# Cross-attention and channel-mix layer in split float32: the projection weights turned inside the projection stage, and the 513-column tile allocated last in the last stage

## Chip, cores and metric

The kernel runs on one core of one Trainium2 chip. The metric is the device time of one execution in microseconds (us); three runs of the kernel before gave 3161.43, 3162.45 and 3162.51, so the median is 3162.45 us. A change in the time of over 0.2% (6.3 us) is called faster or slower below.

## What is computed

The inputs are x (8, 1024, 512), a context ctx (8, 1024, 512), a mask that is all ones, seven 512 x 512 weight matrices (Wq, Wk, Wv, Wo, W_r, W_k, W_v) and two vectors of 512, all float32.

```python
def attention(q_in, mem, mask):                 # 16 heads of 32
    q = split_heads(q_in @ Wq.T)
    k = split_heads(mem @ Wk.T)
    v = split_heads(mem @ Wv.T)
    scores = where(mask, einsum('bhqd,bhkd->bhqk', q, k) / sqrt(32), -inf)
    out = einsum('bhqk,bhkd->bhqd', softmax(scores), v)
    return merge_heads(out) @ Wo.T

def channel_mix(x):                             # x_prev is x shifted by one row, zeros in front
    xr = mu_r * x + (1 - mu_r) * x_prev
    xk = mu_k * x + (1 - mu_k) * x_prev
    return sigmoid(xr @ W_r.T) * (relu(xk @ W_k.T) ** 2 @ W_v.T)

x = x + attention(layernorm(x), ctx, mask)
x = x + channel_mix(layernorm(x))
```

## The kernel before

Four programs run one after the other, each with its own barrier at the end. They are written by hand for each engine: what an engine does stands in its block in the order in which it does it, and semaphores are counted.

1. `prepare_weights` turns Wq, Wk and Wv. A weight matrix comes in as it lies in memory (`qkv_nat`, 1 MB, one DMA each, line 57), TensorE (PE) transposes it 128 x 128 at a time (line 103), four transposes to a PSUM bank and four banks to a matrix, ScalarE (ACT) copies the bank into a float32r tile, the high half (line 113), and VectorE (DVE) subtracts that from the bank, which gives the low half (line 121). Four banks are in turn use. VectorE also makes a row of mask values (line 126), and SyncE (SP) stores it four times and waits until it is stored (line 84 and after). GpSimd (POOL) makes the identity.
2. `project` makes q, k and v for 8 batches of 2 blocks of 512 rows, 16 stages in all. In each stage the block of x is normalised (lines 313 to 326 on VectorE, with one power on GpSimd at line 271), x and ctx are transposed (line 223, two banks `t_bank` in turn, a bank being free again when VectorE has made its low half at line 333), and each of q, k and v takes 4 groups of 12 matmuls with 512 columns (`products`, line 36: for each of four chunks the pairs low-high, high-low, high-high). The stage transposes two banks of ctx, does the first group of q, transposes the two other banks of ctx, does the other three groups of q and the four of k, transposes two banks of the next x, does one group of v, transposes the rest of the next x, and does three groups of v. On VectorE `moments_of` for the next block stands ahead of the low halves of q. Loads of x and ctx run a whole batch ahead (lines 181 and 185); q, k and v go to DRAM (lines 193 and 197).
3. `attend` is unrolled: 64 halves of 32 units, with scores, exponentials, maxima, sums and the product with v. The change doesn't touch it.
4. `finish` does, for each of 16 blocks, the product with Wk (line 36, tiles `xk`, `w1`), the output projection of the next block (`attention_out`: stationary operand `a_half`, moving operand `wo`), the product with Wr (`xr`, `w2`), the transposes of the next block (line 913), and the product with Wv (`kact`, `w3`), 48 matmuls each. The transposed block lies in `xT`, which has one column more than the block, for the row before: 513 columns in each of 4 chunks.

In the names of the profile an engine's output stands left of the arrow. For a matmul the moving operand comes first behind it and the stationary one second. The tiles `c_w` are the weight halves of the last stage, `c_v` and `c_a` its PSUM banks, `a_p` the PSUM banks of the projection stage, `a_t` its banks for transposes.

The tiles of a stage stand in SBUF in the order in which they are allocated, each start rounded up to 32 bytes within a partition. A weight, x or ctx tile takes 8192 bytes in each partition; `xT` of the last stage takes 4 x 513 x 4 = 8208 bytes, which rounds up to 8224 = 8192 + 32. In the built program, therefore, every tile of `finish` that is allocated before `xT` starts at a multiple of 64 bytes (`a_half` at 41600 and 49792), and every big one behind it 32 bytes past a multiple of 64 (`xk` at 105120 and 113312, the halves of `wo` at 162464 and 170656, those of `w1` at 178848 and 187040, of `w2` at 195232 and 203424). In `project` all tiles start at multiples of 64, and any two of them lie a multiple of 8192 bytes apart: the weight halves at 17024 to 57984, `xT` at 98944 and 107136, `cT` at 115328 and 123520.

The functions that the diff touches, and what calls them:

## Time and profile before

| What | Value |
|---|---|
| median of 3 runs | 3162.45 us (3161.43 to 3162.51) |
| time of the profiled execution | 3164.19 us |
| its span, from the first to the last instruction in the trace | 3162.4 us |
| PE busy | 3044.8 us, 96% |
| DVE, ACT, POOL busy | 2168.2, 1553.5, 1773.7 us |
| mean granted TensorE clock | 0.979 of full speed |
| weights prepared | 0 to about 20 us |
| projection | about 20 to 620 us |
| attention | about 622 to 2366 us |
| last stage | about 2367 us to the end |

The span is what the trace covers, and the profiled execution's own time is 1.8 us more; the median of the runs is 1.7 us below that. PE is the engine's matmul side and PEld its weight loads, which overlap with it. The granted clock is a share of the full 2.4 GHz; 0.50 is 1.2 GHz.

### The profile page before, as it was taken

To read this page: it belongs to the slowest core of one execution; us is meant where nothing else is said; L and a number is where in the kernel's file an instruction comes from. 1 tells how busy PE (TensorE), PEld (TensorE's weight loads), DVE (VectorE), ACT (ScalarE), POOL (GpSimd) and SP (SyncE) were. 2 spreads that over 40 slices of the span, in tenths; PEclk is the share of its full clock that TensorE was granted. 3 is DMA by queue.
4 is the path that set the end of the run, shared out by engine and by line. 5 is a ranking of instruction groups with operands and counts; after the bars stand their busy time and mean duration, and the time that the engine had idled before them with its cause. 6 is when DMAs were issued, how large, how long until landed. Compare 5 with 4: busy or idle time off the path is not lost. (4 is left out here: it accounts for less than half of the span.)

```text
span 3162.4 us, 46838 instructions
## 1 busy us (share of the span) xinstructions
PE 3044.8 (96%) x16048; PEld 2006.8 (63%) x16048; DVE 2168.2 (69%) x3801; ACT 1553.5 (49%) x2894; POOL 1773.7 (56%) x1353
## 2 busy tenths in 40 slices
PE   6999999779999999999999999999986999999998
PEld 5888888645555555555555555555534888888887
DVE  4544445377777777777777777777726777777875
ACT  2222222136666666666666666666653433433442
POOL 0000000039999999999999999999971222222120
PEclk8999999979999999999999999999987999999999
DMA  5655555353232323232323232323203233233221
GB/s 186 212 201 200 209 189 199 134 134 87 77 92 72 94 70 96 69 96 69 96 69 96 69 96 69 95 69 96 59 23 109 67 106 106 64 95 106 92 67 53
DMA packets 209966, 331.14 MB, mean 105 GB/s; under 512 B 40064, under 2 KB 74952, under 8 KB 209800
## 3 DMA queue, kind: packets, MB, share of 16 engines
q1 hardware_dynamic: 209800, 329.06, 34.8%
q8 instruction: 88, 1.44, 0.2%
q14 instruction: 78, 0.64, 0.1%
HBM read 209.20 MB, written 118.10 MB: 103 GB/s over the span
## 5 line engine op out<-in xcount | busy, mean ns | idle before, releaser
L682 DVE TENSOR_REDUCE b_part_max<-b_m 128x1 f32<-128x512 f32 x2048 | 1260.4, 679 | 411.4 <-PE b_m L597 411.3
L639 POOL TENSOR_TENSOR b_acc<-b_acc,b_prob 128x512 f32<-128x512 f32 x1024 | 1277.3, 1299 | 0.0
L668 ACT ACTIVATE b_prob<-b_score 128x512 f32<-128x512 f32 x2048 | 1039.0, 620 | 302.7 <-PE b_score L558 184.2
L558 PE MATMUL b_score<-b_q_stack,b_k_stack 99*128 99x512 f32 x2048 | 845.4, 418 | 14.5 <-DMA b_q_stack<-b_max_half 13.3
L597 PE MATMUL b_m<-b_k_stack,b_q_stack 97*128 97x512 f32 x2048 | 817.7, 408 | 23.6 <-DMA b_k_stack<-mask_rows 23.3
L558 PEld LDWEIGHTS b_score<-b_q_stack,b_k_stack 99*128 99x128 f32 x2048 | 386.1, 189 | 367.6 <-issue 211.7
L570 PE MATMUL b_out<-b_prob,b_v_in 128*32 128x512 f32 x4096 | 493.9, 600 | 1.0 <-ACT b_prob L668 1.0
L597 PEld LDWEIGHTS b_m<-b_k_stack,b_q_stack 97*128 97x128 f32 x2048 | 393.8, 192 | 117.8 <-DVE b_part_max L682 45.1
L639 POOL TENSOR_TENSOR b_acc<-b_prob 128x512 f32<-128x512 f32 x256 | 321.4, 1301 | 135.7 <-ACT b_prob L668 135.7
L271 POOL TENSOR_TENSOR a_rstd<-a_variance,a_power 128x4 f32<-128x4 f32 x16 | 16.2, 1012 | 519.1 <-DVE a_variance L321 519.1
L570 PEld LDWEIGHTS b_out<-b_prob,b_v_in 128*32 128x32 f32 x4096 | 107.0, 109 | 239.0 <-issue 175.8
L867 POOL TENSOR_TENSOR c_a_half<-c_a_in,c_a_half 128x2048 fp32r<-128x2048 f32 x15 | 73.4, 4890 | 251.0 <-ACT c_a_half L958 251.0
L36 PE MATMUL c_v<-c_w,c_a_half 128*128 128x512 f32 x768 | 184.5, 399 | 10.3 <-issue 10.3
L36 PE MATMUL c_a<-c_xk,c_w 128*128 128x512 f32 x768 | 180.4, 394 | 8.1 <-DVE c_xk L1086 5.7
L36 PE MATMUL a_p<-a_xT,qkv_w 128*128 128x512 f32 x768 | 182.9, 394 | 0.0
L36 PE MATMUL a_p<-qkv_w,a_cT 128*128 128x512 f32 x768 | 182.7, 394 | 0.0
L871 POOL TENSOR_TENSOR c_rstd<-c_variance,c_power 128x4 f32<-128x4 f32 x16 | 16.2, 1010 | 290.4 <-DVE c_variance L1061 290.4
L36 PE MATMUL c_v<-c_w,c_kact 128*128 128x512 f32 x768 | 178.6, 391 | 0.0
L36 PE MATMUL a_p<-a_cT,qkv_w 128*128 128x512 f32 x768 | 176.8, 389 | 0.0
L36 PE MATMUL c_a<-c_w,c_xr 128*128 128x512 f32 x768 | 176.7, 389 | 0.0
L36 PEld LDWEIGHTS c_v<-c_w,c_a_half 128*128 128x128 f32 x768 | 145.2, 190 | 45.8 <-issue 10.5
L36 PEld LDWEIGHTS c_a<-c_xk,c_w 128*128 128x128 f32 x768 | 146.3, 191 | 39.7 <-issue 6.1
(92 smaller groups left out, 2804.1 us busy)
## 6 DMA issues: line engine op xcount, KB each, us to landing
b_q_stack<-q_half SPq DMA_DIRECT2D x192, 256.0 KB, 4.5
b_k_stack<-k_half SPq DMA_DIRECT2D x384, 128.0 KB
q_half<-a_q_out SPq DMA_DIRECT2D x32, 1024.0 KB, 5.9
k_half<-a_k_out SPq DMA_DIRECT2D x32, 1024.0 KB, 5.4
a_x_in<-in_x_dram SPq DMA_DIRECT2D x16, 1024.0 KB, 7.5
a_c_in<-in_ctx_dram SPq DMA_DIRECT2D x16, 1024.0 KB, 5.4
v_rows<-a_v_out SPq DMA_DIRECT2D x64, 256.0 KB, 2.9
b_v_in<-v_rows SPq DMA_DIRECT2D x32, 512.0 KB, 6.7
```

Source lines behind the costliest of these rows:

```text
L36: last = nc.tensor.matmul(out, stat(s, c), mov(m, c), start=n == 0, stop=n == 3 * C - 1)
L271: nc.gpsimd.tensor_tensor(rstd[:], variance[:], power[:], ALU.pow).then_inc(rstd_made, 1)
L558: nc.tensor.matmul(score[place(n, u) % RING][:], k_stack[p][:, h, kc * P:(kc + 1) * P], q_stack[p][:, n % 2, h, :], start=True, stop=True) ...
L570: last = nc.tensor.matmul(out_bank[h * DH:(h + 1) * DH, :], v_in[p][:, kc, h * DH:(h + 1) * DH], prob[kc][:, h, :], tile_position=(0, h * DH),
L597: last = nc.tensor.matmul(bank[:], q_stack[p][0:STACK, t % 2, h, qt * P:(qt + 1) * P], k_stack[p][0:STACK, h, j * BLK:(j + 1) * BLK], star ...
L639: nc.gpsimd.tensor_tensor(total[:, h, :], prob[0][:, h, :] if kc == 1 else total[:, h, :], prob[kc][:, h, :], ALU.add).then_inc(pool_added, 1)
L668: nc.scalar.activation(prob[kc][:, h, :], score[place(n, u) % RING][:], ACT.Exp).then_inc(read_out, 1)
L682: nc.vector.tensor_reduce(part_max[t % 2][:, col, j:j + 1], bank[:], mybir.AxisListType.X, ALU.max).then_inc(m_free, 1)
L867: nc.gpsimd.tensor_tensor(a_half[1][:], a_in[:], a_half[0][:].bitcast(F32), ALU.subtract).then_inc(a_low, 1)
L871: nc.gpsimd.tensor_tensor(rstd[:], variance[:], power[:], ALU.pow).then_inc(rstd_made, 1)
```

## The change

`prepare_weights` is gone, and so is its barrier. `project` takes the weights and the mask. Its tiles now stand in this order: three `nat` tiles, the six weight halves, the two mask tiles (1024 and 4096 bytes), then the x and ctx tiles and the rest as before. SyncE loads the first block of x, then Wq, then the first block of ctx, then Wk, Wv, the mask, and the second blocks. The weights are transposed in the two banks `t_bank`, Wq ahead of the first x, Wk between groups 1 and 4 of q and Wv between the first groups of k, according to the table `BETWEEN` (after the group with this number: which matrix, which banks). The first two stages stand ahead of the loop, which now starts at 1; `turns` and `weight_turns` count the uses of `t_bank` for the semaphores. The stores of the mask rows are waited for at the end of `project`. In `finish` the tile `xT` is allocated last.

With this the built program has, in `project`, the weight halves at 41600 to 90752, `xT` at 128640 and 136832, `cT` at 145024 and 153216, all multiples of 64. In `finish` the big tiles that stood behind `xT` are 8224 bytes lower and start at multiples of 64 (`xk` 96896 and 105088, `wo` 154240 and 162432, `w1` 170624 and 178816, `w2` 187008 and 195200), and `a_half` stays; `xT` starts at 220128.

```diff
+        nat = [sb(f"nat{k}", [P, C, D]) for k in range(3)]
+        w = [[sb(f"w{k}_{s}", [P, C, D], F32R) for s in range(2)] for k in range(3)]
+        mask_in = sb("mask_in", [B, L], U8)
+        mask_row = sb("mask_row", [B, L], F32R)
         x_in = [sb(f"x_in{j}", [P, TT, D]) for j in range(NB)]
...
+        BETWEEN = {1: (1, range(2)), 2: (1, range(2, C)), C: (2, range(2)), C + 1: (2, range(2, C))}
...
-            for j in range(NB):
-                load_x(0, j)
-                load_c(0, j)
...
+            load_x(0, 0)
+            load_w(0)
+            load_c(0, 0)
+            load_w(1)
+            load_w(2)
+            sp.dma_start(mask_in[:], mask.rearrange("b x y k -> (b x y) k")).then_inc(mask_loaded, 16)
+            load_x(0, 1)
+            load_c(0, 1)
+            sp.wait_ge(mask_made, 1)
+            for g in range(G):
+                sp.dma_start(mask_rows.rearrange("(b g) k -> g b k", g=G)[g], mask_row[:].bitcast(F32)
+                             ).then_inc(mask_stored, 16)
...
         @block.tensor
         def _(pe):
+            def turn_w(k, banks):
+                if 0 in banks:
+                    pe.wait_ge(w_loaded[k], 16)
+                for c in banks:
+                    pe.wait_ge(t_free, weight_turns(k) + c + 1)
+                    for o in range(C):
+                        last = nc.tensor.transpose(t_bank[c % 2][:, o * P:(o + 1) * P],
+                                                   nat[k][:, o, c * P:(c + 1) * P], ident[:])
+                    last.then_inc(w_turned, 1)
...
                         if first + o == 0:
                             turn_c(i, j, range(2, C))
+                        if begin and first + o in BETWEEN:
+                            turn_w(*BETWEEN[first + o])
+                if begin:
+                    pe.wait_ge(t_free, weight_turns(2) + C + 2)
...
+            pe.wait_ge(identity_made, 2)
+            turn_w(0, range(C))
             turn_x(0, 0, range(C))
-            with pe.Fori(0, B - 1) as i:
+            stage(0, 0, (0, 1), begin=True)
+            stage(0, 1, (1, 0))
+            with pe.Fori(1, B - 1) as i:
...
             moments_of(0, 0)
             normalise(0, 0)
+            weight_low(0, range(C))
             split_low(0, 0, 0, xT)
-            with dve.Fori(0, B - 1) as i:
+            dve.wait_ge(mask_loaded, 16)
+            nc.vector.tensor_scalar(mask_row[:], mask_in[:], MASKED, -MASKED, ALU.mult, ALU.add).then_inc(mask_made, 1)
+            stage(0, 0, (0, 1), begin=True)
+            stage(0, 1, (1, 0))
+            with dve.Fori(1, B - 1) as i:
...
         xn = sb("xn", [P, TT, D])
-        xT = sb("xT", [P, C, 1 + BLK])
         part = [sb(f"part{c}", [P, BLK]) for c in range(3)]
...
         rstd = sb("rstd", [P, TT])
+        xT = sb("xT", [P, C, 1 + BLK])
```

SP's queue at the start of the program, before (`qkv_nat0` to `2` are Wq, Wk and Wv as loaded):

```order
L57 DMA qkv_nat0<-in_L0_xattn_Wq_dram 128x4x512
L57 DMA qkv_nat1<-in_L0_xattn_Wk_dram 128x4x512
L57 DMA qkv_nat2<-in_L0_xattn_Wv_dram 128x4x512
L81 DMA mask_in<-in_mask_Bx1x1xS2_bf1_dram 8x1024
L84 DMA mask_rows<-mask_row 8x1024 x4
L64 UNCONDITIONAL_BRANCH
L178 UNCONDITIONAL_BRANCH
L181 DMA a_x_in0<-in_x_dram 128x4x512
L185 DMA a_c_in0<-in_ctx_1024_dram 128x4x512
L181 DMA a_x_in1<-in_x_dram 128x4x512
L185 DMA a_c_in1<-in_ctx_1024_dram 128x4x512
```

and now:

```order
L131 DMA a_x_in0<-in_x_dram 128x4x512
L151 DMA a_nat0<-in_L0_xattn_Wq_dram 128x4x512
L135 DMA a_c_in0<-in_ctx_1024_dram 128x4x512
L151 DMA a_nat1<-in_L0_xattn_Wk_dram 128x4x512
L151 DMA a_nat2<-in_L0_xattn_Wv_dram 128x4x512
L158 DMA a_mask_in<-in_mask_Bx1x1xS2_bf1_dram 8x1024
L131 DMA a_x_in1<-in_x_dram 128x4x512
L135 DMA a_c_in1<-in_ctx_1024_dram 128x4x512
L163 DMA mask_rows<-a_mask_row 8x1024 x4
```

The first x is the first of eight loads of 1 MB or less instead of the first behind a stored mask; the second x is the sixth load of 1 MB.

VectorE's order in the first stage of the changed kernel, behind the first normalisation (`a_w1_1` is the low half of Wk, `a_w2_1` that of Wv), in shortened names:

```order
L324 TENSOR_TENSOR a_xT<-a_t,a_xT 128x512 x4
L360 TENSOR_SCALAR a_mask_row<-a_mask_in 8x1024
L324 TENSOR_TENSOR a_cT<-a_t,a_cT 128x512 x4
L304 BN_STATS a_stats<-a_x_in 128x6 x4
L309 BN_AGGR a_moments<-a_stats 128x2 x4
L312 TENSOR_SCALAR a_variance<-a_moments 128x4
L341 SCALAR_TENSOR_TENSOR a_q_out<-a_p,a_q_out 128x512 x2
L330 TENSOR_TENSOR a_w_1<-a_t,a_w_0 128x512 x2
L341 SCALAR_TENSOR_TENSOR a_q_out<-a_p,a_q_out 128x512
L330 TENSOR_TENSOR a_w_1<-a_t,a_w_0 128x512 x2
L341 SCALAR_TENSOR_TENSOR a_q_out<-a_p,a_q_out 128x512
```

Before, the four rows of `a_q_out` stood directly behind the three of the statistics, and the twelve subtractions for the weights stood at the very start; four of them now stand ahead of those for `a_xT`, and the first two of Wk's stand behind the statistics of the next block.

## Rows read from the trace of the kernel before

**Rows 1.** The page: span, PE's busy share and its granted clock in 40 slices
```profile
span 3162.4 us, 46838 instructions
...
PE   6999999779999999999999999999986999999998
...
PEclk8999999979999999999999999999987999999999
```

**Rows 2.** The chain that ended last, from 2560 us on, shares by line
```profile
by line: PE c_v L36 47.1%; PE c_a L36 47.0%; PE c_t L913 2.3%; ACT c_xT L964 1.2%; issue 0.9%; DVE o_nat L1135 0.3%; ACTq L963 0.1%; DVE o_nat L1132 0.1%; DVEq L721 0.1%; ACT o_nat L988 0.1%
```

**Rows 3.** Timeline 0 to 40 us (start, length, engine, line, operation, count, idle before)
```profile
0.76 0.46 SPq L57 DMA_DIRECT2D qkv_nat<-in_L_xattn_Wq_dram  x1
...
1.26 0.50 SPq L57 DMA_DIRECT2D qkv_nat<-in_L_xattn_Wk_dram  x1
...
6.47 7.86 PE L103 MATMUL qkv_bank<-ident,qkv_nat 128*128 128x128 f32 x48 [6.47 <-DMA qkv_nat<-in_L_xattn_Wq_dram]
...
15.92 0.67 DVE L126 TENSOR_SCALAR mask_row<-mask_in 8x1024 fp32r<-8x1024 uint8 x1
...
20.75 0.41 SPq L181 DMA_DIRECT2D a_x_in<-in_x_dram  x1
...
26.05 2.47 DVE L313 BATCH_NORM_STATS2 a_stats<-a_x_in 128x6 f32<-128x512 f32 x4 [9.46 <-DMA a_x_in<-in_x_dram]
...
32.37 1.97 PE L223 MATMUL a_t<-ident,a_x_in 128*128 128x128 f32 x8 [18.04 <-DVE a_x_in L326]
...
34.90 1.92 PE L223 MATMUL a_t<-ident,a_x_in 128*128 128x128 f32 x8 [0.56 <-DVE a_xT L333]
...
38.64 3.01 PE L36 MATMUL a_p<-a_xT,qkv_w 128*128 128x512 f32 x12
```

**Rows 4.** DMA issues: count, KB each, us from issue to landing
```profile
qkv_nat<-in_L_xattn_Wq_dram SPq DMA_DIRECT2D x1, 1024.0 KB, 5.6
qkv_nat<-in_L_xattn_Wk_dram SPq DMA_DIRECT2D x1, 1024.0 KB, 7.8
```

**Rows 5.** PE alone, 6 to 9 us
```profile
6.47 2.79 PE L103 MATMUL qkv_bank<-ident,qkv_nat 128*128 128x128 f32 x12 [6.47 <-DMA qkv_nat<-in_L_xattn_Wq_dram]
```

**Rows 6.** Windows: PE, PEld, DVE, ACT, POOL busy, then granted clock, DMA share, GB/s
```profile
6.40:9.00 2.60, 2.53 (x12) 2.56 (x13) 0.69 (x1) 1.16 (x2) 0.00 (x0) 1.00 1.03 392
...
32.40:36.60 4.20, 3.64 (x16) 2.96 (x16) 1.38 (x2) 1.75 (x3) 0.00 (x0) 0.50 0.27 100
36.60:40.00 3.40, 2.65 (x16) 1.99 (x15) 2.52 (x4) 1.83 (x4) 0.00 (x0) 1.00 0.00 0
```

**Rows 7.** Timeline 60 to 98 us, PE's rows of one stage
```profile
74.12 1.04 PE L223 MATMUL a_t<-ident,a_c_in 128*128 128x128 f32 x8
...
74.92 3.01 PE L36 MATMUL a_p<-a_xT,qkv_w 128*128 128x512 f32 x12
...
86.82 11.05 PE L36 MATMUL a_p<-a_cT,qkv_w 128*128 128x512 f32 x48
...
97.70 1.04 PE L223 MATMUL a_t<-ident,a_x_in 128*128 128x128 f32 x8
```

**Rows 8.** Timeline 42 to 49 us, DVE's rows in the first stage
```profile
42.76 1.29 DVE L333 TENSOR_TENSOR a_cT<-a_t,a_cT 128x512 fp32r<-128x512 f32 x2 [2.51 <-ACT a_cT L282]
...
43.96 2.46 DVE L313 BATCH_NORM_STATS2 a_stats<-a_x_in 128x6 f32<-128x512 f32 x4
...
47.10 1.29 DVE L344 SCALAR_TENSOR_TENSOR a_q_out<-a_p,a_q_out 128x512 fp32r<-128x512 f32 x2
```

**Rows 9.** Timeline of PE in the last stage, 2567 to 2601 us
```profile
2567.20 11.05 PE L36 MATMUL c_a<-c_xk,c_w 128*128 128x512 f32 x48
2578.09 11.35 PE L36 MATMUL c_v<-c_w,c_a_half 128*128 128x512 f32 x48
...
2589.28 11.04 PE L36 MATMUL c_a<-c_w,c_xr 128*128 128x512 f32 x48
2600.16 1.03 PE L913 MATMUL c_t<-ident,c_xn 128*128 128x128 f32 x8
```

More of the change, by code:

```diff
@@ L173, in project, with turns, weight_turns @@
         block = ctx.enter_context(nc.Block())
+        def turns(i, j, before):
+            weights_before = C if isinstance(i, int) and i == 0 and j == 0 else 3 * C
+            return (NB * i + j) * 2 * C + (weights_before + before)
+        def weight_turns(k):
+            return 0 if k == 0 else 2 * C + k * C
         @block.sync
@@ L282, in split_high, with weight_high, stage @@
                     nc.scalar.activation(dst[:, c, :], t_bank[c % 2][:], ACT.Copy).then_inc(turned_high, 1)
-            def stage(i, j, ahead):
+            def weight_high(k, banks):
+                for c in banks:
+                    act.wait_ge(w_turned, k * C + c + 1)
+                    nc.scalar.activation(w[k][0][:, c, :], t_bank[c % 2][:], ACT.Copy).then_inc(turned_high, 1)
+            def stage(i, j, ahead, begin=False):
                 n = NB * i + j
```

110 lines of the change are left out of this document (34 added, 76 removed).

## The prediction

> **What bounds the kernel.** The page first: PE is busy in nearly every slice; only the first slice (6 tenths), the one around 600 us and those around 2350 us fall off [rows 1]. The chain of waits of the last stage is PE to 94%, its two product lines [rows 2]; so there a matmul that gets shorter shortens the kernel one for one, and VectorE, ScalarE and GpSimd work beside it. Two stretches matter: the start, where PE does little before its first product at 38.64 us [rows 3], and PE's pace in the last stage [rows 9].
>
> In the start the reader is to see a chain in series: weights landed at 6.4, turned by 14.3, mask row at 15.9, barrier, first x asked for at 20.75, its statistics at 26.05, its first transpose at 32.37, first product at 38.64 [rows 3]. PE has nothing but 7.9 us of weight transposes in the first 32 us.
>
> **Part 1, the start.** I follow the first product, and call its time T; T is 38.64 before.
>
> The first x is now the first load. Wq, issued at 0.76, landed 5.6 us later [rows 3, 4], so x lands at 6.4. From statistics to the first transpose took 32.37 - 26.05 = 6.3 us [rows 3], so the normalised x stands at 12.7. Wq is the second load; the second of the equal loads before landed 1.26 + 7.8 = 9.1 us in [rows 3, 4], so a MB takes 2.7 us where loads queue up. So PE can turn two banks of Wq at 9.1, but VectorE, whose order puts the normalisation first, frees the first bank only at 12.7 + 0.7 = 13.4. From 13.5 on PE, ScalarE and VectorE work in the two-bank rhythm of the x transposes: 34.90 - 32.37 = 2.5 us for a pair of banks [rows 3]. Ahead of the product stand the second pair of Wq and then the same x work that took 38.64 - 32.37 = 6.3 us. T = 13.5 + 2.5 + 6.3 = 22.3.
>
> The rhythm of those rows is one at the lower clock: the granted clock is 0.50 from 32.4 to 36.6 us, with nothing on PE before, and 1.00 behind that [rows 6]. At the higher clock four transposes take 0.5 instead of 0.9 us (1.04 us for eight against 1.97 [rows 7, 3]), so each of three pairs would be 0.4 us shorter, and T = 21.0. PE's work starts earlier than its continuous part, at 9.1, so the clock may rise a pair sooner: I take T = 22.0, with 21.0 and 22.3 as ends. The lead is 38.6 - 22.0 = 16.6 us.
>
> One row speaks for the lower end: the granted clock reads 1.00 from 6.4 to 9.0 [rows 6], yet 12 transposes take 2.79 us there, which is the slow pace [rows 5]. The Trainium skill (TensorE: Matmul & The Clock Gate, Part 1: The HAM clock gate) says that the throttled state is the default and activity releases it. By that rule the changed kernel turns its first banks at 1.2 GHz whatever the row says, and T stays near 22.3; by the row alone it would be 21.0.
>
> What is paid back: Wk and Wv are turned between products, four breaks of two banks in the first stage. In a stage of today one such break stands inside the four groups of q: 86.82 - 74.92 = 11.90 us for 48 matmuls, against 97.70 - 86.82 = 10.88 for the 48 of k without one [rows 7]; 1.02 us a break, 4.1 for four. The transposes of Wq and x ahead of T are in T already.
>
> Waits inside the first stage: VectorE has the statistics of the next block ahead of the low halves of q. Before, ctx's last two low halves came at T + 4.1, the statistics at T + 5.3, the first low half of q at T + 8.5 [rows 8]. Now the low halves of Wk's first pair follow two of q (1.3 us each pair [rows 8]), so the two banks are free at T + 10.4 and T + 11.1. PE wants them after three groups and two breaks, 3 x 2.72 + 2 x 1.02 = T + 10.2, and 0.4 later: a wait of some 0.5 us in all, between 0 and 0.9. The pairs behind it have more room: VectorE has the next block's normalisation and one low half of k ahead of Wv's first pair, PE a group and a break more. The mask row (0.67 [rows 3]) stands behind the low halves of x, so it delays ctx's, not T, and PE's first group of 3.0 us [rows 7] covers that.
>
> Queues: the second x is the sixth MB, so it lands near 6.4 + 5 x 2.7 = 19.9, and VectorE asks for it at T + 5.3 = 27. SP waits for the mask row before its four stores and its loop; nothing of its loop is wanted before the row is made, at about 23. The stores, which stand between the mask row and the first x on the path today, go beside the products; they and the removed barrier are inside the lead.
>
> Sum of part 1: 16.6 - 4.1 - 0.5 = **12.0 us saved**, ends 11.2 (T = 22.3, wait 0.4 longer) and 13.5. The later stages move as they are; the loop's two unrolled stages do the same work.
>
> **Part 2, xT last.** In the last stage 48 matmuls from start to start take 10.89 (`xk` with `w1`), 11.19 (`a_half` with `wo`) and 10.88 us (`xr` with `w2`) [rows 9]. The granted clock is in its top tenth in every slice there [rows 1], and the slow 48 have the same shapes and no gap in them. What sets them apart in the program is where their tiles lie: `a_half` at a multiple of 64 bytes, `wo` 32 past one, while every other pair is alike in this. In the projection, where all lie at multiples of 64, 48 take 10.88 as well [rows 7]. After the change all do. If that is the cause, 0.30 us go in each of the 15 passes of the loop that show it: **4.5 us saved**. If it isn't, 0, and the ends of this term are 4.7 (the pass outside the loop too) and the loss in the third rival. VectorE's and ScalarE's tiles move too, but they hold about 2% of the chain there [rows 2]; I cost them at nothing, and PE covers them.
>
> A rule speaks against this term. The Trainium skill (SBUF — State Buffer, Who interferes with whom) says that PE and ACT never wait on anyone, and lists two independent read ports for PE, one for the moving operand and one for weight loads. By that rule addresses would leave the pace alone, and part 2 would be 0. It doesn't explain the 11.19; I let the row decide, and keep the rule as the first rival.
>
> **Sum.** 12.0 + 4.5 = 16.5. Against the profiled span: 3162.4 - 16.5 = 3145.9, so an own time of 3147.7. The median of the runs is 1.7 below the profiled execution's: 3162.45 - 16.5 = **3146.0 us**. Chance 0.60, own range 3144.0 to 3147.5.
>
> **Rivals.**
> 1. The 11.19 has another cause (the tile that GpSimd has just written, or the place in the loop). For it: the rule above, and that only one pair of tiles shows it. Against: it begins with the first matmul of the 48 and ends with the last. Then only part 1 is left: 3162.45 - 12.0 = 3150.5, from 3149.0 to 3151.3. Chance 0.28.
> 2. The change doesn't get its lead: the second x lands late, behind Wk and Wv, and holds VectorE's queue, with q's low halves and Wk's behind it. It decides from a landing at 27 us on, 7 us later than worked out, and costs one for one; 5 us more would leave about 3151. Or the loads of Wq and ctx slow x's. Chance 0.05.
> 3. It gets slower. What counts isn't the 32 bytes but the distance of the two tiles: every quick pair today is a multiple of 8192 bytes apart, the slow one 6176 over it. The mask tiles now push the projection's x and ctx tiles to 5120 over a multiple of 8192 from the weights, and `wo` stays 6144 over from `a_half`. Then all 16 x 144 = 2304 matmuls of the projection take 0.30/48 = 6.25 ns more each, 14.4 us, and part 2 brings nothing: 3162.45 - 12.0 + 14.4 = 3164.9. It decides from 5.2 ns a matmul on, where it eats the lead. Against it: within a pair of tiles the slices already differ by 0 to 1536 bytes, over a chunk's end by 2048, without a trace in the pace. Chance 0.07.
>
> **How the numbers follow.** From 3143.5 to 3151.5 lie nearly all of the forecast and the first rival and a part of the second: 0.8 and a little more, less what I may have missed in T. A change of 0.2% is 6.3 us, about what a measurement here can tell from none. The forecast and the first rival are both faster by more than that, with most of the second: 0.91. The third rival ends within 0.2%, on the slow side: same 0.07. Slower by over 0.2% needs a mechanism that isn't here: 0.02.
>
> **What would show it.** First product at 21 to 22.3 us; second stage's first ctx transposes near 22.0 + 35.5 + 4.6 = 62 instead of 74.1; PE gap of about 0.5 us before Wk's second pair; the projection's last product 12 us earlier; the 48 matmuls of `a_half` with `wo` at 10.9. Wrong: a T beyond 23, a wait of VectorE for the second x, an 11.19 that stays, or a q group slower than 2.72 in the projection.

## The result, and the profile after

The changed kernel takes 3142.82 us (median of 4 runs, 3141.69 to 3144.09) beside 3162.01 of the kernel before (4 runs, 3161.43 to 3162.51): a ratio of 0.9939, 95% interval 0.9922 to 0.9957. That is 19.2 us (0.6%) less and faster, where 16.5 us were forecast; the time is 0.7 us below the lower end of the range, 3143.5. The profiled execution took 3143.51 us, with a span of 3141.7.

The page of the changed kernel, the lines that answer to [rows 1]:

```profile
span 3141.7 us, 46798 instructions
...
PE   8999999789999999999999999999986999999998
...
PEclk9999999879999999999999999999987999999999
```

PE's first slice has gone from 6 tenths to 8. The timeline of PE in the changed kernel, from the first transpose of Wq to the end of the first stage (start, length, engine, line, operation, count, idle time before), answers to [rows 3, 7]:

```profile
9.04 1.94 PE L187 MATMUL a_t<-ident,a_nat 128*128 128x128 f32 x8 [9.04 <-DMA a_nat<-in_L_xattn_Wq_dram]
13.17 1.97 PE L187 MATMUL a_t<-ident,a_nat 128*128 128x128 f32 x8 [2.19 <-DVE a_w L330]
15.79 1.94 PE L195 MATMUL a_t<-ident,a_x_in 128*128 128x128 f32 x8 [0.65 <-DVE a_w L330]
...
20.91 1.94 PE L195 MATMUL a_t<-ident,a_c_in 128*128 128x128 f32 x8 [0.65 <-DVE a_xT L324]
22.50 4.27 PE L36 MATMUL a_p<-a_xT,a_w 128*128 128x512 f32 x12
...
27.40 3.00 PE L36 MATMUL a_p<-a_xT,a_w 128*128 128x512 f32 x12
30.23 1.03 PE L187 MATMUL a_t<-ident,a_nat 128*128 128x128 f32 x8
31.02 2.98 PE L36 MATMUL a_p<-a_xT,a_w 128*128 128x512 f32 x12
34.11 1.26 PE L187 MATMUL a_t<-ident,a_nat 128*128 128x128 f32 x8
35.12 3.01 PE L36 MATMUL a_p<-a_xT,a_w 128*128 128x512 f32 x12
37.97 2.89 PE L36 MATMUL a_p<-a_cT,a_w 128*128 128x512 f32 x12
40.70 1.03 PE L187 MATMUL a_t<-ident,a_nat 128*128 128x128 f32 x8
41.48 2.99 PE L36 MATMUL a_p<-a_cT,a_w 128*128 128x512 f32 x12
44.31 1.04 PE L187 MATMUL a_t<-ident,a_nat 128*128 128x128 f32 x8
45.10 5.73 PE L36 MATMUL a_p<-a_cT,a_w 128*128 128x512 f32 x24
...
63.38 1.03 PE L195 MATMUL a_t<-ident,a_c_in 128*128 128x128 f32 x8
```

The reader is to see three things. The first product is at 22.50 us instead of 38.64. Eight transposes still take 1.94 to 1.97 us up to that point, twice the 1.04 of later ones, and the first product's 12 matmuls take 4.27 us instead of 3.01: the clock rose only inside them. Between products the breaks are short: from product to product over a break are 3.62 us (27.40 to 31.02, and 41.48 to 45.10) and 3.51 (37.97 to 41.48), against 2.73 for a product's 12 matmuls up to the break (37.97 to 40.70). The break with Wk's second pair takes 4.10 (31.02 to 35.12). The second stage's first transposes are at 63.38 instead of 74.12, 10.7 us earlier.

PE in the last stage of the changed kernel, the same view:

```profile
2458.71 11.04 PE L36 MATMUL c_a<-c_xk,c_w 128*128 128x512 f32 x48
2469.59 11.04 PE L36 MATMUL c_v<-c_w,c_a_half 128*128 128x512 f32 x48
2480.47 4.70 PE L36 MATMUL c_a<-c_w,c_xr 128*128 128x512 f32 x20
```

The 48 of `a_half` with `wo` now take 10.88 us from start to start (2480.47 - 2469.59) like all others, instead of 11.19 [rows 9].

**Where the 20.7 us between the two profiled spans are.** Two marks cut each trace into three stretches: GpSimd's memset that opens the attention stage, and the last stage's first transposes on PE. They stand in these rows of the changed kernel:

```profile
612.28 3.54 POOL L630 MEMSET b_prob<- 2x2048 f32 x2 [66.90 <-POOLq L66]
...
2351.92 5.91 PE L893 MATMUL c_v<-ident,o_nat 128*128 128x128 f32 x32 [6.43 <-PEq L377]
```

Before, they are at 622.95 and 2367.87. So 10.7 us came up to the first mark, 5.3 us between the marks (1744.9 to 1739.6), and 4.7 us behind the second (794.5 to 789.8). The middle stretch is the attention stage, in which the change alters nothing; the forecast had nothing for it. Either the change does something there, or its length differs from one execution to the next. That, and whether 10.7 or the 12.0 forecast is the worth of part 1, is what the experiments had to tell.

### The profile page after: what moved, and what is told of

Its sections match the earlier page's. It is cut to its first block and busy times, and to the rows that moved or that the text cites. A ratio compares the mean times of both kernels' runs of the same rounds, so it can differ in the third digit from the quotient of the medians.

```text
span 3141.7 us, 46798 instructions
## 1 busy us (share of the span) xinstructions
PE 3039.7 (97%) x16048; PEld 2007.1 (64%) x16048; DVE 2167.1 (69%) x3801; ACT 1553.1 (49%) x2894; POOL 1772.7 (56%) x1353
## 5 line engine op out<-in xcount | busy, mean ns | idle before, releaser
L562 PE MATMUL b_score<-b_q_stack,b_k_stack 99*128 99x512 f32 x2048 | 843.7, 417 | 14.5 <-DMA b_q_stack<-b_max_half 13.4
L36 PE MATMUL a_p<-a_xT,a_w 128*128 128x512 f32 x768 | 184.8, 396 | 0.0
L36 PE MATMUL a_p<-a_w,a_cT 128*128 128x512 f32 x768 | 182.7, 394 | 0.0
L36 PE MATMUL a_p<-a_cT,a_w 128*128 128x512 f32 x768 | 177.3, 389 | 0.0
```

The lines of the kernel that those rows point to most:

```text
L36: last = nc.tensor.matmul(out, stat(s, c), mov(m, c), start=n == 0, stop=n == 3 * C - 1)
L562: nc.tensor.matmul(score[place(n, u) % RING][:], k_stack[p][:, h, kc * P:(kc + 1) * P], q_stack[p][:, n % 2, h, :], start=True, stop=True) ...
```

## The experiments

Each gain below is taken from the medians of runs on one chip, beside runs of the kernel before. The diffs are against the changed kernel unless the text says otherwise; `...` marks lines left out.

**The half with xT alone.** The kernel before, with the one tile allocated last:

```diff
         xn = sb("xn", [P, TT, D])
-        xT = sb("xT", [P, C, 1 + BLK])
...
         rstd = sb("rstd", [P, TT])
+        xT = sb("xT", [P, C, 1 + BLK])
```

> The kernel before with one edit: xT of the last stage allocated last; the start is as before. Theory A (a matmul is slowed by 0.30/48 us when its moving and its stationary tile lie 32 bytes apart modulo 64): the 48 matmuls of a_half with wo go from 11.19 to 10.88 us in each of 15 passes, 4.6 us in all, the kernel 4.6 us faster, ratio 0.9985. Rival B (that pace has another cause and went by chance): no change. On the 4 us that the changed kernel gained beyond the forecast, all of it in the attention stage: theory C (it is the state that the attention starts in, its phase against the clock's steps, which differs from one execution to the next): the attention stage, from its first matmul to its last, comes out anywhere within 3 us of the 1720.6 us of before. Theory D (it comes with the earlier start) : as before within 0.5 us.

Measured: 3157.24 us (11 runs, 3154.28 to 3159.74) beside 3161.80 (27 runs): 4.6 us less, ratio 0.9985 (0.9976 to 0.9994). The last stage's row reads

```profile
2485.84 11.04 PE L36 MATMUL c_v<-c_w,c_a_half 128*128 128x512 f32 x48
```

in place of 11.35. The place of the tiles is the cause of the 11.19, and not the data's producer or the place in the loop: both stayed.

**The half with the weights alone.** The changed kernel with `xT` back in its old place:

```diff
         xn = sb("xn", [P, TT, D])
+        xT = sb("xT", [P, C, 1 + BLK])
...
         rstd = sb("rstd", [P, TT])
-        xT = sb("xT", [P, C, 1 + BLK])
```

> The changed kernel with one edit: xT of the last stage back in its old place. Theory A: 48 matmuls of a_half with wo take 11.19 us again, and the kernel is 4.6 us slower than the changed one, about 3147.4, ratio 0.9954 to before. Rival B: it equals the changed kernel. The start should read as in the changed kernel: first product at 22.5 us, second stage's first ctx transposes at 63.4, the end of the projection 10.7 us earlier than before. Theory C lets the attention stage differ from the changed kernel's by up to 3 us; theory D has it within 0.5 us of the changed kernel's.

Measured: 3149.59 us (5 runs, 3148.02 to 3151.72): 12.2 us less, ratio 0.9965 (0.9951 to 0.9978). The slow 48 are back (11.19 us from start to start). The halves make 16.8 us, and the whole had 19.2.

**Both operands 32 bytes off.** Against the kernel before, one pad of 32 bytes ahead of `a_in` and `a_half` and one behind `xT`, so that both tiles lie at 32 past a multiple of 64:

```diff
+        sb("pad", [P, 8])
         a_in = sb("a_in", [P, G, BLK])
         a_half = [sb(f"a_half{s}", [P, G, BLK], F32R) for s in range(2)]
...
         xT = sb("xT", [P, C, 1 + BLK])
+        sb("pad2", [P, 8])
```

> The kernel before with a tile of 32 bytes ahead of a_in and another behind xT in the last stage, so that a_half lies 32 bytes past a multiple of 64 like wo and all the other weight tiles; xT keeps its place in the order. Theory A in its relative form (only the difference of the two tiles modulo 64 counts): the 48 matmuls of a_half with wo take 10.88 us, the kernel is 4.6 us faster. Its absolute form (a tile has to lie at a multiple of 64 to be quick, or wo does): they stay at 11.19 and the time is as before.

Measured: 3158.86 us (10 runs, 3157.64 to 3160.00), 2.9 us less, ratio 0.9992 (0.9983 to 1.0002), so by the medians alone it can't be told from no change. The row in question is neither the slow nor the quick one:

```profile
2473.41 11.04 PE L36 MATMUL c_a<-c_xk,c_w 128*128 128x512 f32 x48
2484.29 11.15 PE L36 MATMUL c_v<-c_w,c_a_half 128*128 128x512 f32 x48
2495.28 6.05 PE L36 MATMUL c_a<-c_w,c_xr 128*128 128x512 f32 x26
```

10.99 us from start to start, where one form of the expectation had 10.88 and the other 11.19: both missed. With the two pads the tiles are 64 bytes past a multiple of 256 apart (41632 and 162528), where before they were 32 past one (41600 and 162464). `a_half` and `wo` have both moved, so this run alone doesn't tell distance from place; the kernel of its own below does.

**The projection's tiles 32 bytes off.** One line in the changed kernel:

```diff
+        sb("pad", [P, 8])
         x_in = [sb(f"x_in{j}", [P, TT, D]) for j in range(NB)]
```

> The changed kernel with a tile of 32 bytes between the mask row and x_in in the projection, so that every x and ctx tile lies 32 bytes past a multiple of 64 and the weight halves at multiples of 64. Theory A: all 16 x 144 product matmuls there slow from 0.2267 to about 0.233 us; 48 of k take 11.19 instead of 10.88 us; of q and v the first 12 behind the transposes are at that pace already, so about 0.23 us each is added there: 16 x (0.30 + 2 x 0.23) = 12 us slower than the changed kernel, 3155. Rival B: as the changed kernel.

Measured: 3156.22 us (10 runs, 3151.99 to 3159.96), ratio 0.9984 (0.9974 to 0.9993): this one line takes 13.4 us back from the 3142.8 of the changed kernel. One stage of the projection in its timeline:

```profile
76.01 11.36 PE L36 MATMUL a_p<-a_cT,a_w 128*128 128x512 f32 x48
87.20 1.04 PE L196 MATMUL a_t<-ident,a_x_in 128*128 128x128 f32 x8
```

48 matmuls in 11.19 us, the slow pace, in a stage that never had it. The memset that opens the attention stage comes at 624.24 instead of 612.28, 12.0 us later, and 12.7 later than in the mean of the five kernels with the new start (table below). All 2304 matmuls at 6.25 ns each would have made 14.4. The stages say why it is less: k's 48 go from 10.89 to 11.20 us, but q's and v's, which have transposes ahead of their first 12 and behind them, only from 11.11 to 11.37 and 11.35. That is 0.81 us a stage and 13.0 in 16. It also settles the third rival: in the changed kernel the projection's tiles are 87040 bytes apart, 5120 over a multiple of 8192, at the quick pace; 32 bytes more, and it is the slow one.

**The changed kernel again,** unaltered.

> The changed kernel unaltered, a second time. The two halves alone gave 12.2 us (weights turned inside the projection) and 4.6 us (xT last), sum 16.8; together the change gave 19.2. Theory A (the halves add up, the rest of 2.4 us is the attention stage's length, which differs from one profiled execution to the next by up to 2.8 us with unchanged code, and the small number of runs): the gain here is 15.5 to 18.5 us, median 3143.5 to 3146.5 beside a before of 3162. Rival B (the halves together bring something that neither brings alone): 19 to 20 us again, 3142.8. In both the last stage's a_half x wo products start 227 ns apart and the first product is at 22 to 22.6 us.

Measured: 3142.77 us (5 runs, 3141.60 to 3145.86) beside 3161.21 (9 runs): 18.4 us, ratio 0.9942 (0.9928 to 0.9956). The gain lies at the upper end of what theory A gave (15.5 to 18.5), the median itself is rival B's 3142.8, so the run doesn't tell them apart; the trace tells more (below).

**The kernel before again,** for a second trace.

> The kernel before unaltered, for a second trace of it. If the first trace's start was a quick one (first product at 38.64 us, where the two experiments with the same start had 39.38 and 39.70), the first product is here at 39.2 to 39.8 us and the projection's last product at 617.4 to 618.7; if 38.64 is the rule, at 38.4 to 38.9. Middle of the attention stage (score 64 to score 1984 of its list) 1566 to 1570 us.

Measured: one run, 3162.19 us. PE's timeline at its start:

```profile
37.93 1.97 PE L223 MATMUL a_t<-ident,a_c_in 128*128 128x128 f32 x8 [0.56 <-DVE a_xT L333]
39.55 3.90 PE L36 MATMUL a_p<-a_xT,qkv_w 128*128 128x512 f32 x12
```

The first product is at 39.55, and its 12 matmuls take 3.90 us: here the clock rose inside them, while in the first trace it had risen ahead, with 3.01 us for the same 12 [rows 3]. The four other kernels with this start have their first product at 39.55 to 40.08 (table below), so the one that the forecast read was a quick one. The memset of the attention stage is at 624.77 instead of 622.95.

**The pace against the operands' distance, by itself.** A kernel of its own, that loads a part of x, copies it to two stationary and two moving tiles, and runs blocks of 48 matmuls; its core:

```python
                for g in range(4):
                    n = 0
                    for c in range(C):
                        for s, m in ((1, 0), (0, 1), (0, 0)):
                            last = nc.tensor.matmul(bank[g][:], sta[s][0:rows, a + c * 512 + g * P:a + c * 512 + (g + 1) * P],
                                                    mov[m][0:rows, b + c * 512:b + (c + 1) * 512], start=n == 0, stop=n == 11)
                            n += 1
```

> This leaves out the whole computation: 33 blocks of 48 float32r products of 512 columns on loaded numbers, one block for each pair of places of the stationary and the moving tiles, first with 128 rows, then with 97. Theory (the pace goes by the distance of the two operands' addresses modulo 128 bytes): a block takes 10.88 us where the distance is a multiple of 128 bytes, whatever the places themselves are (0/0, 32/32, 16/16 and 128, 256, 512, 4096 bytes apart), about 10.98 us where it is 64 bytes, and 11.19 us where it is 32 or 96; 16 bytes not known, between 10.9 and 11.3. Rival 1 (the places themselves count, each alone): 32/32 is as slow as 0/32. Rival 2 (the number of rows counts, since xT with 513 columns is read by 128 rows): the blocks of 97 rows show another table. Rival 3 (neither; the pace came from the writes that ran beside the products): all blocks alike, 10.88 us.

The windows of that run, each cut from the first matmul of a block to the first of the next (the length is the block's time; the count takes in the tail of the one ahead), for the places (stationary, moving) in bytes (0,16), (0,32), (0,64), then (32,32), (32,96), (0,128), (0,256), (0,512), then (16,16):

```profile
35.54:46.65 11.11, 11.11 (x49) 9.02 (x48) 0.00 (x0) 0.00 (x0) 0.00 (x0) 1.00 0.01 1
46.65:57.85 11.20, 11.20 (x49) 9.00 (x48) 0.00 (x0) 0.00 (x0) 0.00 (x0) 1.00 0.00 0
57.85:68.84 10.99, 10.99 (x49) 9.01 (x48) 0.00 (x0) 0.00 (x0) 0.00 (x0) 1.00 0.00 0
...
113.68:124.61 10.93, 10.93 (x49) 9.01 (x48) 0.00 (x0) 0.00 (x0) 0.00 (x0) 1.00 0.00 0
124.61:135.61 11.00, 11.00 (x49) 9.01 (x48) 0.00 (x0) 0.00 (x0) 0.00 (x0) 1.00 0.01 1
135.61:146.81 11.20, 11.20 (x49) 9.01 (x48) 0.00 (x0) 0.00 (x0) 0.00 (x0) 1.00 0.00 0
146.81:157.71 10.90, 10.90 (x49) 9.01 (x48) 0.00 (x0) 0.00 (x0) 0.00 (x0) 1.00 0.00 0
157.71:168.59 10.88, 10.88 (x49) 9.01 (x48) 0.00 (x0) 0.00 (x0) 0.00 (x0) 1.00 0.01 2
...
190.64:201.73 11.09, 11.09 (x49) 9.02 (x48) 0.00 (x0) 0.00 (x0) 0.00 (x0) 1.00 0.00 0
```

The blocks left out between them are (0,96) with 11.21 us, (32,0) with 11.19, (64,0) with 11.20, (96,0) with 11.24, (0,4096) with 10.89 and (128,0) with 11.16. The very first block, (0,0), was in part at the low clock (12.36 us); with 97 rows it takes 10.92. No other engine works there, and the pace still goes by the distance. Quick (10.88 to 10.93) are the distances 0, 256, 512 and 4096, with one exception: places 16 and 16 take 11.09, at distance 0. So at 16 bytes a tile's own place has a part too; the big kernel has no tile at such a place, as each start is rounded up to 32 bytes. All other distances tried cost 0.1 to 0.4 us per 48. The theory had 128 bytes as the step; 128 in either direction costs 0.3, so of the steps tried 256 is the first that is free. 64 bytes with the moving tile ahead is the cheap one (10.99 and 11.00), just as the kernel of the pads had 10.99; 64 the other way costs 11.20. The same blocks with 97 rows came out within 0.01 us of these, so rows as such play no part.

**The clock kept up.** The changed kernel with transposes of the identity, into a bank that nothing reads, ahead of Wq's first pair and between its pairs:

```diff
-            turn_w(0, range(C))
+            for _ in range(50):
+                nc.tensor.transpose(p_bank[5][:, 0:P], ident[:], ident[:])
+            turn_w(0, range(2))
+            for _ in range(24):
+                nc.tensor.transpose(p_bank[5][:, 0:P], ident[:], ident[:])
+            turn_w(0, range(2, C))
```

> The changed kernel with 50 transposes of the identity ahead of Wq's first pair and 24 between its pairs, written to a bank that nothing reads, so that TensorE is busy from about 6 us on. Theory (the low clock of the first 25 us costs what the trace shows at it: 8 transposes of Wq 1.94 us instead of 0.97, the first product's 12 matmuls 4.27 us instead of 2.72): the first product is at 20.2 to 22.0 us, its 12 matmuls take 2.7 to 3.0 us, and the gain against the changed kernel is 1.5 to 3.5 us, median 3140 to 3144 if that one is at 3145. Rival (the clock does not rise before 25 us whatever runs ahead): the first group takes 4.3 us again and the time is the changed kernel's within 0.5 us, or up to 1 us worse where dummy transposes delay Wq's.

Measured: 3142.18 us (5 runs, 3139.82 to 3143.75), 0.6 less than the changed kernel beside it, which is within the spread. In its trace the clock was up, eight transposes took 1.10 to 1.25 us, the first product came at 20.32 with 2.99 us, and the memset of the attention stage at 608.82, 2.7 us ahead of the mean of the five kernels with the new start. In a later kernel with the same dummy transposes (below) it fell again:

```profile
15.39 1.17 PE L195 MATMUL a_t<-ident,a_x_in 128*128 128x128 f32 x8 [1.07 <-DVE a_w L335]
17.43 1.97 PE L195 MATMUL a_t<-ident,a_x_in 128*128 128x128 f32 x8 [0.87 <-DVE a_xT L329]
...
21.64 2.84 PE L36 MATMUL a_p<-a_xT,a_w 128*128 128x512 f32 x6
```

So with the same transposes ahead the clock was up at 20 us in one execution and down again from 17.4 us on in the other (granted clock 0.50 from 20 to 23 us). The gain expected, 1.5 to 3.5 us, is in the start of the one trace and not in the medians.

**The attention stage's products, by themselves.** They start 233 to 234 ns apart although q and k lie a multiple of 256 bytes apart. A kernel of its own again, in their order:

```python
st, mv = (k_st, q_mv) if n % 2 == 0 else (q_st, k_mv)
...
rows = P if kind == "rows" else 97 if kind == "bank" or n % 2 else 99
```

> This leaves out the whole computation: 22 blocks of 48 products as the attention stage makes them (each with a bank of its own; the stationary tile from k and the moving one from q, and then the reverse), with k's place moved against q's by 0 to 192 bytes. In the kernel such products start 233 to 234 ns apart, although q and k lie a multiple of 256 bytes apart; the products of the projection, at the same distance, 227. Theory A (what sets the pace is the distance of the stationary tile that is being loaded from the moving tile that is being read at that time, and with the two roles changing at each product this is a place within the same tile): the alternating blocks take 11.2 us whatever k's place is, the blocks with one direction 10.88 at distance 0 and 11.2 at 128 bytes, and pairs in each direction lie between. Theory B (each product's own two operands): the alternating blocks take 10.88 us at distance 0 and 11.2 at 32, 96, 128 and 192 bytes, and what the kernel adds comes from elsewhere (a semaphore told after each product, the other engines' reads). Theory C (a new bank for each product, or 97 and 99 rows in turn, costs it): the block with one bank for all, or with 128 rows, is at 10.88 and all others at 11.2.

The windows of that run, cut as above: the last stretch of 97 and 99 rows in turn with a semaphore told after each matmul stands between 128 rows always and 97 rows always:

```profile
207.19:218.09 10.90, 10.90 (x49) 9.01 (x48) 0.00 (x0) 0.00 (x0) 0.00 (x0) 1.00 0.00 0
218.09:229.30 11.21, 11.21 (x49) 9.12 (x48) 0.00 (x0) 0.00 (x0) 0.00 (x0) 1.00 0.01 1
229.30:240.19 10.89, 10.89 (x49) 9.01 (x48) 0.00 (x0) 0.00 (x0) 0.00 (x0) 1.00 0.00 0
```

None of the three theories holds as written: one bank for all took 11.21 as well, and one direction at distance 0 took 11.2. The 19 blocks with a change of rows (the first, partly at the low clock, left out) took 11.07 to 11.51, the two without it 10.89 and 10.91.

**Which numbers of rows.** The same kernel, with other pairs of numbers of rows:

```python
last = product(n, st, mv, odd if n % 2 else even)
```

> This leaves out the whole computation: 18 blocks of 48 products in the order of the attention stage, at distance 0, with other numbers of rows in the even and the odd products (the kernel's are 99 and 97). The run before it had 11.21 us a block for 99 and 97 in turn, 10.89 for 97 alone and 10.91 for 128 alone. Theory A (a change of the number of rows between one product and the next costs 6.5 ns): 99 with 99 and 98 with 98 take 10.88 us a block, 97 with 128 and 96 with 97 take 11.2. Theory B (99 itself costs, 13 ns a product): 99 with 99 takes 11.5 us, 97 with 128 10.9. Theory C (rows 96 to 99 fall into a row group that 96 does not have, and only groups count): 96 with 97 is 11.2 and 97 with 99 would be 10.88, against the run before.

Windows of the blocks 97 with 97, 99 with 99, 97 with 128, 99 with 128, 97 with 99:

```profile
38.65:49.56 10.91, 10.91 (x50) 9.02 (x49) 0.00 (x0) 0.00 (x0) 0.00 (x0) 1.00 0.01 2
49.56:60.46 10.90, 10.90 (x49) 9.01 (x48) 0.00 (x0) 0.00 (x0) 0.00 (x0) 1.00 0.00 0
...
71.37:82.58 11.21, 11.21 (x50) 9.12 (x49) 0.00 (x0) 0.00 (x0) 0.00 (x0) 1.00 0.01 1
82.58:93.78 11.20, 11.20 (x50) 9.12 (x49) 0.00 (x0) 0.00 (x0) 0.00 (x0) 1.00 0.00 0
93.78:104.98 11.20, 11.20 (x50) 9.12 (x49) 0.00 (x0) 0.00 (x0) 0.00 (x0) 1.00 0.01 1
```

Theory A holds: where the number of rows isn't that of the one ahead, the next matmul starts (11.20 - 10.90)/48 = 6.3 ns later. 99 with 99 is quick, so B falls, and 97 with 99 is slow like 96 with 97 (11.20), so C falls.

**The same number of rows in the kernel.**

```diff
+        zeros = sb("zeros", [2, HG, BLK])
...
+                sp.dma_start(q_stack[p][STACK:STACK + 2, j, :, :].bitcast(F32), zeros[:]).then_inc(q_loaded[p][j], 16)
...
-                    last = nc.tensor.matmul(bank[:], q_stack[p][0:STACK, t % 2, h, qt * P:(qt + 1) * P],
-                                            k_stack[p][0:STACK, h, j * BLK:(j + 1) * BLK], start=True, stop=True)
+                    last = nc.tensor.matmul(bank[:], q_stack[p][:, t % 2, h, qt * P:(qt + 1) * P],
+                                            k_stack[p][:, h, j * BLK:(j + 1) * BLK], start=True, stop=True)
```

> The changed kernel, in which the attention stage's two kinds of products read the same 99 rows: the products of the tile that looks for the maxima (97 rows) read two more rows, in which q now holds zeros (loaded by one more DMA for each half of a group), so that they add nothing. In the kernel before it a score's product (99 rows) and a tile's (97) come in turn and start 233 to 234 ns apart; 97 with 97 and 99 with 99 alone were at 227. The trace has 3632 places where one kind follows the other. Theory (the change of the number of rows costs 6.4 ns each time): 3632 x 6.4 ns = 23 us less, between 18 and 26, the median at 3120 beside a changed kernel of 3142.8, and the products in the attention stage start 227 ns apart. Rival (GpSimd, busy for 95 per cent of the attention stage, or the exponentials then hold the stage): 5 to 15 us less, with waits of TensorE for read_out or pool_added that it didn't have. In both the start and the last stage stay as they were.

Measured: 3142.39 us (5 runs, 3141.90 to 3144.69): nothing that can be told from the changed kernel's 3142.8, where 23 us were expected. A window of the attention stage, of the changed kernel and then of this one:

```profile
1200.00:1700.00 500.00, 500.00 (x2941) 264.95 (x2934) 383.57 (x686) 326.95 (x647) 476.94 (x384) 1.00 0.30 80
```

```profile
1200.00:1700.00 500.00, 500.00 (x2951) 261.29 (x2951) 384.69 (x688) 327.85 (x650) 478.43 (x385) 1.00 0.32 81
```

PE gets through 10 matmuls more in these 500 us, and 9 more from 700 to 1200 us, 0.3%, where 6.3 ns in each of the 3632 places would be 1.4%. From the start of one product to the next of the other kind most are 224 to 236 ns now, 233 in the middle, where the changed kernel has 228 to 240, 235 in the middle, and the kernel of its own had 227. GpSimd, VectorE and ScalarE all work on the same memory there, which the kernel of its own leaves out; that they hold it back is argued and not shown. The stage's first product also comes 18.9 us behind its first memset instead of 16.8, for the zeros and their DMA. The rival's waits didn't come.

**Both together.** The edit of the run before with the transposes of the identity.

> The run before it together with the transposes of the identity ahead of Wq's (the earlier experiment on the clock, which had 0.6 us by the medians and 2 to 4 by the traces of the projection's end). Theory: both add up, 0.5 to 3 us under e11, about 3118. Rival: the time of e11 within 0.5 us.

Measured: 3142.81 us (5 runs, 3140.61 to 3143.94), beside 3160.81 of before: 18.0 us, ratio 0.9940 (0.9926 to 0.9953). No version here beats the changed kernel by more than the runs can tell.

**The whole and its halves side by side,** three unaltered kernels on one chip.

> The changed kernel beside its two halves and before, all on one chip in one sitting. Theory A (the halves add up; 12.2 and 4.6 us came from other sittings than 19.2 and 18.4 did): the three medians fit within 1.5 us of each other, gain of the whole = gain of the weights' half + gain of xT's half, and with the traces' 13.0 + 4.5 us the whole is at 16.5 to 18.5 us. Rival B (together they bring 2 us that neither brings): the whole is at 18 to 19.5 again and the halves at 12 and 4.6. The last stage's a_half x wo products start 227 ns apart, last stage 699.0 us.

> The weights' half alone, beside the whole. Theory A: 13 to 14.5 us less than before (so many that with 4.6 they make the whole). Rival B: 12.2 us again, and 2 us are left over. First product at 21.6 to 22.4 us, projection's last at 603 to 605.5, last stage 703.5.

> The half with xT allocated last alone, beside the whole: 4.6 us less than before in both theories (4 to 5); theory A also takes 5 to 6 us, if the weights' half is at 12 to 13. Projection's last product at 616 to 618.6 us, last stage 699.0.

Measured, beside 3164.64 us of the kernel before (15 runs, 3159.39 to 3167.18): the whole 3145.76 (3142.51 to 3146.76), 18.9 less, 0.9941 (0.9927 to 0.9955); the weights' half 3151.38 (3148.21 to 3151.83), 13.3 less, 0.9961 (0.9947 to 0.9975); xT's half 3158.46 (3156.31 to 3160.09), 6.2 less, 0.9982 (0.9973 to 0.9991). Here the halves make 19.4 and the whole 18.9. Within the runs' spread they add up; the whole needs nothing that neither half brings. xT's half at 6.2 was above the 4 to 5 expected, while the last stage in its trace is as long as in the first such kernel: the other 1.7 us are not from the last stage.

## Why the prediction came out as it did

With all traces, the three stretches can be told from their spread. The marks are those named above, in us:

| kernels | first product | memset of attention | attention stretch | last stretch |
|---|---|---|---|---|
| before; before again | 38.64; 39.55 | 622.95; 624.77 | 1744.9; 1741.9 | 794.5; 793.8 |
| xT's half; again | 39.71; 39.57 | 624.77; 624.87 | 1743.2; 1743.2 | 790.1; 790.2 |
| both 32 bytes off | 40.08 | 625.62 | 1741.6 | 791.0 |
| weights' half; again | 22.41; 22.42 | 611.92; 611.57 | 1743.9; 1740.8 | 794.0; 794.0 |
| changed; again; beside | 22.50; 21.77; 22.30 | 612.28; 610.28; 611.40 | 1739.6; 1744.0; 1743.5 | 789.8; 789.1; 789.0 |

**Part 1, 12.0 us forecast, 13.1 measured.** The memset comes at 624.6 in the mean of the five kernels with the old start and at 611.5 in the five with the new. The mechanism held; of its sizes the two terms of the lead and the term paid back were off:

- *T = 22.0, ends 21.0 and 22.3.* The five are 21.77 to 22.50, mean 22.3, three of them past the later end. The weight pair at 9.04 (9.1), the normalised x and the first bank free at about 13.2 (13.4) and the pairs 2.5 to 2.6 us apart (2.5) came nearly as worked out. The choice of one pair at the higher clock was right in one trace of the five ("again", with its first product's 12 matmuls at 3.00 us); in the one above they took 4.27. In that last trace the granted clock reads 1.00 in every window from the start on, while eight transposes take 1.94 us, as in this window (PE's busy time stands behind the length, the granted clock third from the end):

```profile
9.04:11.00 1.96, 1.94 (x8) 1.53 (x8) 0.78 (x6) 0.60 (x1) 1.02 (x1) 1.00 1.06 393
```

So the row of [rows 6] misled and the pace of [rows 5] was right: ahead of the clock's first change the row did not show the level. The Trainium skill (TensorE: Matmul & The Clock Gate, Part 1: The HAM clock gate) says that the throttled state is the default; these 1.94 us agree with it.
- *T is 38.64 before.* This is the earliest of five starts, whose mean is 39.5. The lead is 17.2 and not 16.6. **This is the first step that failed: one execution's start was taken as the kernel's,** which made the lead 0.6 us too small. The same holds for the 10.7 us between the two traces of the result, a quick start against a slow one.
- *Paid back, 4.1 + 0.5 = 4.6.* Three of the four breaks in the trace cost 3.62 - 2.73 = 0.9 or 3.51 - 2.73 = 0.8, and Wk's second pair 4.10 - 2.73 = 1.4, of which 0.5 is the forecast wait: 4.0 in all. In the trace of "again", whose first product was as quick as before, the second stage's first transposes come 61.38 - 21.77 = 39.6 us behind it, against 74.12 - 38.64 = 35.5 before: 4.1 paid back. This term of the sum was 0.5 us too big: the 1.02 for a break came from the four groups of q against the four of k, and q's first group has transposes ahead of it as well, so a part of the difference wasn't the break's.

**Part 2, 4.5 us forecast, 4.5 measured.** The last stretch is 794.1 us in the four kernels with the slow 48 and 789.6 in the five with `xT` last. The cause given (32 bytes between the tiles' places) holds; the half alone, the pad in the projection and the kernel of its own show it. Its wording was too simple: not a multiple of 64 for each tile, but the distance between the two, with 256 bytes as the free step of those tried. That wording would have let a distance of 64 or 128 bytes pass as harmless. That the changed kernel's pairs lie at a free distance (`a_half` and `wo` 440 x 256 bytes apart, the projection's weights and `xT` 340 x 256) was luck as far as that wording goes. The Trainium skill (SBUF — State Buffer, Who interferes with whom) says that PE never waits on anyone, and gives it independent read ports for the moving operand and for weight loads. The prediction's first rival took from this that addresses leave the pace alone. That doesn't follow from it and isn't so: with no other engine at work, 48 matmuls took 10.88 or 11.20 us by the distance alone. The measurement decides; what in the engine makes the difference stays open.

**The sum.** 13.1 + 4.5 = 17.6 us, where three comparisons of medians gave 19.2, 18.4 and 18.9. The forecast's 3146.0 is 3.2 us above the result. Of these, about 1.1 us are the two terms of part 1, 0.4 are the kernel before itself (3162.45 in the forecast, 3162.01 beside the result), and 1.6 are in neither part. Between the three traces of the changed kernel and the two of before, the spans differ by 18.4 us in the mean: 12.5 up to the first mark, 1.0 in the attention stretch and 4.9 behind it. So a part of those 1.6 us may lie in the attention stretch, which no edit of either half touches and which goes from 1739.6 to 1744.9 us over these traces.

Much of its spread is at its end. From the last product of `b_score` with `q_stack` to the last stage's first transposes it is 16.7 us in five of the ten traces in the table (before, both 32 bytes off, the first of the weights' half, changed again and beside) and 13.3 to 14.1 in the other five, so in the kernel before and in the changed one alike. The last 24 matmuls of the stage, in the changed kernel's first trace and then in "again":

```profile
2342.71 1.06 PE L586 MATMUL b_score<-b_acc,b_ones_block 128*32 128x512 f32 x8 [0.68 <-POOL b_acc L643]
2343.59 1.90 PE L586 MATMUL b_score<-b_prob,b_ones_block 128*32 128x512 f32 x16
```

```profile
2343.37 1.30 PE L586 MATMUL b_score<-b_acc,b_ones_block 128*32 128x512 f32 x8 [2.36 <-POOL b_acc L643]
2344.43 3.42 PE L586 MATMUL b_score<-b_prob,b_ones_block 128*32 128x512 f32 x16
```

In the second PE waits 1.7 us longer for GpSimd, and then takes 3.42 us instead of 1.90 for the same 16, with a granted clock of 0.75 from 2345 to 2350 us; in the first it was 0.97 there, and 0.66 from 2325 to 2330. That is 3.4 of the 4.4 us between these two attention stretches, with the same kernel. So most of the 5.3 us that the result's two traces differ by there came from such an end (16.7 before, 13.3 after). What decides which of the two an execution gets wasn't traced, and with so few traces an effect of the change of 1 us or so can't be excluded.

The second step that failed is **the range, and with it the attention stage costed at nothing**: its lower end, 3143.5, took in the costs of the two parts and left no room for a stretch of 1740 us that varies by 5 us between executions. With 1 us more on that side it would have held the result.

**The rivals.** The first (another cause for the 11.19) fell with xT's half. The second (a late x) fell with the trace: VectorE takes up the second x at 29.08 without a wait, T + 6.6, where T + 5.3 was forecast; the slow clock of the first product is most of the difference. The third (distance of 8192) fell, although its core, that the distance counts and not each place, was right: only the step is not 8192, and 256 is the smallest that was free. The pad of 32 bytes showed its price, 12 to 13 us over the projection.

## What to carry to other kernels

Where a loop of matmuls is PE to over 90% and one pair of tiles runs 3% slower than others of the same shape, look at where the tiles lie before looking at the code: keep stationary and moving tiles a multiple of 256 bytes apart (shown here for float32r matmuls of 512 columns), and allocate tiles of odd length last. A stage that stands alone ahead of the first product (loads, turns, splits, a barrier) goes between the products of the next one at the price of its transposes, here 0.9 us a break. Before a forecast to 1 us, read the start and the untouched stretches in more than one execution, and make the range wide enough for the stretches costed at nothing.

## What the runs showed of the hardware that was not expected

- 48 float32r matmuls of 512 columns take 10.88 to 10.93 us at the clock's upper level (2.4 GHz, granted clock 1.00 in those windows) where stationary and moving tiles are 0, 256, 512 or 4096 bytes apart and both start at multiples of 32 bytes, 10.99 at 64 with the moving tile ahead, 11.11 to 11.24 at 16, 32, 96 and 128 (and 64 the other way), with all other engines idle. With both at 16 bytes past the start they take 11.09.
- A change in the number of rows from one matmul to the next (97 and 99, 97 and 128, 99 and 128) costs 6.3 ns; the number itself costs nothing (10.89 to 10.91 us per 48 for 97, 98, 99 and 128 rows). In the attention stage its removal brought 0.3% instead of 1.4%.
- The clock of the start rises at a different point in each execution: the first product's 12 matmuls took 3.01 and 3.90 us in the kernel before, 4.27 and 3.00 in the changed one. 74 transposes that nobody needs had it up at 20 us in one kernel, and in another it fell again at 17.4 us, with 4.21 us for the first product's 12.
- At the end of the attention stage the same 16 matmuls take 1.90 us in some executions and 2.8 to 3.5 in others (both in the kernel before and in the changed one), as the granted clock is up or down there.
